# A mask made by a three-operand VectorE instruction instead of a two-scalar one

**Trace summary.** The page is one execution under the profiler, slowest core; times in us unless marked ns, Lnnn a source line. Parts: engine busy times, 40 slices in busy tenths (PEclk is TensorE's granted clock), DMA queues, the critical chain, the costliest instruction groups (busy, mean ns, idle before and its releaser), DMA issues.

```text
span 718.7 us, 17483 instructions
## 1 busy us (share of the span) xinstructions
PE 653.0 (91%) x6378; PEld 489.9 (68%) x6378; DVE 600.8 (84%) x1515; ACT 539.4 (75%) x852; POOL 512.9 (71%) x541
## 2 busy tenths in 40 slices
PE   3999799998799999999999998799999999999972
PEld 2888577776456666666666666676777777777751
DVE  4799679998778888988898886798888888888872
ACT  1555589987478777787777776588899899899882
POOL 6477559999675677767777765467776777767785
PEclk9999999999589999999999999999999999999996
DMA  9900000000000000000000000000100000100001
GB/s 255 279 3 1 2 0 1 2 1 2 0 1 2 3 1 2 1 2 1 2 2 2 2 1 2 1 2 1 31 16 16 16 17 16 31 16 16 16 16 44
DMA packets 28897, 14.91 MB, mean 21 GB/s; under 512 B 1926, under 2 KB 28812, under 8 KB 28812
## 3 DMA queue, kind: packets, MB, share of 16 engines
q1 hardware_dynamic: 25344, 12.59, 6.8%
q10 hardware_dynamic: 3468, 1.20, 0.8%
HBM read 9.59 MB, written 4.19 MB: 19 GB/s over the span
## 4 chain that ended last, share of the span: by engine, by line
PE 50%; DVE 18%; POOL 15%; issue 8%; POOLq 4%; ACT 4%; DMA 1%; DVEq 0%; ACTq 0%
PE pair L1083 15%; POOL arena L666 7%; PE pair L1269 5%; POOLq L527 4%; PE quad L1218 4%; DVE arena L993 3%; DVE nmx L999 3%; POOL yb L673 3%; POOL X L532 2%; PE quad L1136 2%; PE pair L1234 2%; PE pair L1248 2%; PE pair L1240 2%; POOL ln L526 2%; PE pair L1205 2%
## 5 line engine op out<-in xcount | busy, mean ns | idle before, releaser
L666 POOL TENSOR_TENSOR arena<-arena,nmx 128x1024 f32<-128x1024 f32 x64 | 121.3, 1896 | 74.0 <-DVE nmx L999 73.8
L644 POOL TENSOR_TENSOR arena<-arena,nmx 128x1024 f32<-128x1024 f32 x64 | 121.3, 1895 | 68.2 <-DVE nmx L1021 68.2
L1083 PE MATMUL pair<-identf,arena 128*128 128x128 f32 x1088 | 151.9, 282 | 0.9 <-DVE yb L1045 0.9
L1083 PEld LDWEIGHTS pair<-identf,arena 128*128 128x128 f32 x1088 | 118.1, 142 | 32.0 <-issue 31.0
L532 POOL TENSOR_SCALAR X<-yb,ln 128x128 f32<-128x128 f32 x256 | 113.7, 456 | 8.6 <-issue 8.6
L526 POOL TENSOR_TENSOR ln<-ln,neghalf 128x4 f32<-128x4 f32 x64 | 66.7, 1043 | 32.8 <-DVE ln L566 32.7
L792 ACT ACTIVATE arena<-quad 128x1024 f32<-128x1024 f32 x64 | 66.2, 1034 | 25.4 <-PE quad L1172 25.3
L1012 DVE TENSOR_TENSOR arena<-quad,mask 128x1024 f32<-128x1024 f32 x64 | 77.7, 1214 | 3.5 <-PE quad L1218 2.9
L1021 DVE TENSOR_REDUCE nmx<-arena 128x8 f32<-128x1024 f32 x64 | 78.0, 1218 | 1.8
L999 DVE TENSOR_REDUCE nmx<-arena 128x8 f32<-128x1024 f32 x64 | 78.0, 1218 | 1.7
L993 DVE TENSOR_TENSOR arena<-quad,arena 128x1024 f32<-128x1024 f32 x64 | 77.6, 1213 | 2.0 <-ACT arena L792 1.8
(11 more groups left out here) (190 smaller groups left out, 1431.9 us busy)
## 6 DMA issues: line engine op xcount, KB each, us to landing
X<-in_x SPq DMA_DIRECT2D x16, 256.0 KB, 5.5
arena<-in_adj SPq DMA_DIRECT2D x16, 256.0 KB, 5.6
out<-X SPq DMA_DIRECT2D x16, 256.0 KB, 2.3
nat_all<-in_L_gnn_W ACTq DMA_DIRECT2D x2, 64.0 KB, 5.3
w<-in_L_gnn_W ACTq DMA_DIRECT2D x2, 64.0 KB, 5.9
nat_all<-in_L_gnn_W_loop ACTq DMA_DIRECT2D x1, 64.0 KB, 2.7
nat_all<-in_L_gnn_Wg_loop ACTq DMA_DIRECT2D x1, 64.0 KB, 3.4
nat_all<-in_L_gnn_a ACTq DMA_DIRECT2D x1, 64.0 KB, 5.1
```

Source lines behind the costliest of these rows:

```text
L644: nc.gpsimd.tensor_tensor(v3(P2[t % 3], HEADS), v3(P2[t % 3], HEADS), nmx2[t % 2][:].unsqueeze(2).broadcast_to([128, HEADS, N]), ALU.add)\
L666: nc.gpsimd.tensor_tensor(v3(p, HEADS), v3(p, HEADS), nmx2[(t - 1) % 2][:].unsqueeze(2).broadcast_to([128, HEADS, N]), ALU.add)\
L1083: last = nc.tensor.transpose(dst[:, cols(i)], src[:, cols(i)], identf[:])
```

**Old kernel.**

| what | value |
|---|---|
| time, median of 3 runs | 723.36 us (722.78 to 723.52) |
| the profiled execution's own time | 720.54 us |
| its span | 718.7 us |
| PE busy | 653.0 us (91%) |
| DVE busy | 600.8 us (84%) |
| ACT busy | 539.4 us (75%) |
| POOL busy | 512.9 us (71%) |

**Task.**

```python
def _L2_gnn_ref(x, adjacency, Wq, bq, ...):          # H = 8 heads, D = 16
    q = heads(x @ Wq.T + bq); k = heads(x @ Wk.T + bk); v = heads(x @ Wv.T + bv)
    scores = jnp.einsum('bhnd,bhmd->bhnm', q, k) / math.sqrt(D)
    mask = adjacency[:, None, :, :] == 0
    scores = jnp.where(mask, -jnp.inf, scores)
    w = jax.nn.softmax(scores, axis=-1)
    ...
x = _layernorm(x + _L0_gnn_ref(x, nodemask, adj, ...), axis=-1)
x = _layernorm(x + _L1_gnn_ref(x, adj, ...), axis=-1)   # one head, leaky relu of the logits, elu
x = _layernorm(x + _L2_gnn_ref(x, adj, ...), axis=-1)
x = _layernorm(x + _L3_gnn_ref(x, adj, ...), axis=-1)   # 8 heads
```

**Modification.** The mask of layer 2 is computed by `scalar_tensor_tensor`, (adj == 0) * masked, where `masked` is a float32 column of -1e30 that is broadcast over the 512 columns by a stride of zero. Before, it was `tensor_scalar` with two constants. A memset of the new column is put at the start of VectorE's program. Results, order and semaphores are the same.

```diff
+        masked = sb("masked", [128, 1])
...
         @block.vector
         def _(dve):
+            nc.vector.memset(masked[:], MASKED)
             nc.vector.memset(bias3[:], 0.0).then_inc(sem("dve_set"), 1)
...
                 if real(t):
-                    nc.vector.tensor_scalar(mask2[:, bass.ts(t, W)], adj_of(t), 0.0, MASKED, ALU.is_equal, ALU.mult)\
+                    nc.vector.scalar_tensor_tensor(mask2[:, bass.ts(t, W)], adj_of(t), 0.0, masked[:].broadcast_to([128, W]), ALU.is_equal, ALU.mult)\
                       .then_inc(sem("mask2_made"), 1)
```

**After the run.** The kernel now needs 0.51% more time.

The changed kernel takes 727.28 us (median of 6 runs, 725.35 to 728.06) against 723.44 us before (722.78 to 724.23): a ratio of 1.0051, 95% interval 1.0037 to 1.0066. It is slower by about 3.8 us. Its profiled execution took 726.93 us, with a span of 725.1 us.

A forecast was written before the change was run, and what follows sets the result against it. Layer 1 was taken as held by a TensorE and ScalarE loop of 5.86 us a batch, VectorE close behind. A 0.3 us later start less 0.55 us given back, about -0.25 us, gave 723.1 us, range 722.1 to 724.2.

The forecast's parts named there:

- the price of the new mask: Layer 1 masks on VectorE: the three-operand form priced at 0.68 us, against 1.23 us at the median for the two-scalar form.
- The sign of VectorE's change: VectorE in layer 1: about 0.55 us less in a usual batch, 0.25 us more where GpSimd is idle.
- The limit of the layer: Layer 1: the 5.86 us TensorE loop stays, so little of 7 us reaches the end; 0.4 plus perhaps 0.15 us returned.
- The way to slower: Int32 source and broadcast column make the mask 1.5 us, VectorE 6.2 us a batch: 727.5 us; slower by over 0.2%: 0.07.
- The start of the layer: Layer 1 start: first two masks 0.25 and 0.14 us longer, so the first exponential starts about 0.3 us later, on the chain.
- The memset: One-column memset at the program's start: lies ahead of waits for loads; no time was added for it.

**Why the prediction was wrong.**

The prediction was 723.1 us, between 722.1 and 724.2, with 7% for slower. Measured were 727.28 us against 723.44 us.

**The main cause.** The new mask takes 1.50 us at the median instead of 1.23, because it waits for GpSimd just as the old one did and then runs at its own slower pace. Both start 0.31 us after GpSimd's residual add of 1.27 us and stand beside it for 0.95 us. After the add's end the two-scalar form needs 0.29 us and the three-operand form 0.55 us. VectorE's step grows from 6.01 to 6.28 us, further over the TensorE loop of 5.86 us. The slack is used up after five batches, the chain of waits of layer 1 moves onto VectorE, and the last eight batches take 6.27 us each. From the layer's first exponential to layer 2's first copy of x, 87.0 us have become 90.2 us. With the later start of the layer, 0.6 us (below), that comes to 3.8 us, by which the timed runs differ; this sum is an estimate from several traces.

**The step that failed: the price of the new mask.** The prediction took 0.68 us, the mean of another three-operand instruction (the elu) in the same stretch, and said that this too was measured beside GpSimd work. The 0.68 us holds only when no wait is in it. The elu starts ahead of GpSimd's subtraction, and the subtraction bears the wait, as the trace of the kernel before shows (start us, us, instruction):

```profile
133.30 0.68 DVE L970 SCALAR_TENSOR_TENSOR elu<-z,elu 128x512 f32<-128x512 f32 x1
133.46 1.42 POOL L630 TENSOR_TENSOR work<-work,nm 128x512 f32<-128x512 f32 x1 [0.29 <-DVE nm L965]
...
91.09 1.04 POOL L630 TENSOR_TENSOR work<-work,nm 128x512 f32<-128x512 f32 x1 [2.77 <-DVE nm L965]
```

Started with the elu still running the subtraction took 1.42 us, against 1.04 us with no elu beside it. The mask starts behind the add and bears the wait itself. The two-scalar mask had this written in its row, 0.41 us at the fastest and 1.23 us at the median: the 0.82 us between them is a wait that a three-operand form inherits (0.68 + 0.82 = 1.50, as measured). The Trainium skill, "SBUF — State Buffer", section "Who interferes with whom", names the rule: VectorE and GpSimd share a port pair, an instruction holds it for its whole length, and on VectorE the two-port modes need it, and so do two SBUF inputs against a GpSimd instruction that reads SBUF; whichever comes first goes first. The runs agree with the order and the length of the waits, though no trace names the port. With the add cut to 128 columns (0.46 us) the mask took 0.78 us. With a one-input form that also sums its output it took 0.68 us each time, also in the twelve steps where it started beside the full add.

**The sign of VectorE's change.** From this price came 0.55 us less per step; measured is 0.27 us more. At half width the three-operand mask took 1.24 us, the duration of the old one, and the kernel 723.16 us against 723.17. So it is the 0.27 us per mask that carry the loss inside the layer.

**The limit of the layer was read rightly.** The prediction said that VectorE was close behind a TensorE loop of 5.86 us, so that freeing it would return little. With the one-input form VectorE was freed: from the first exponential to layer 2's first copy of x the trace has 86.50 us instead of 87.03, so 0.53 us are given back where 0.55 were predicted. The time was 722.36 us against 723.17, a difference within its interval (ratio 0.9983 to 1.0015). The same reading should have warned of the other side: with 6.01 us for VectorE against 5.86 only the slack of the first batches could absorb a longer mask.

**The way to slower was named with the wrong reason.** The prediction's rival had 1.5 us for the mask, 6.2 us a step and 727.5 us, close to what came. The total agrees partly by luck: it counted fourteen batches that lose 0.3 us each, where eight lost 0.41 us each and the start of the layer added its share. And it put the 1.5 us down to the int32 source and the broadcast column. Those cost nothing beyond 0.68 us: with GpSimd idle the new mask took 0.680 us. Tied to GpSimd's add, which the wait in the old mask's row pointed to, it should have been the main case and not one of 7%.

**The start of the layer** was right in kind and too small. Predicted were 0.3 us. With the new mask and the add cut to 128 columns, a kernel whose trace has full clock there, the first exponential starts 89.91 - 79.00 = 10.91 us after TensorE's last aggregation of layer 0, against 88.45 - 78.11 = 10.34 us before the change: 0.57 us, and the chain runs through the first two masks. The step that was mis-sized is the second mask. It was taken to grow from 0.54 to 0.68 us, but starts 0.25 us before GpSimd's scalings of layer 0 end and waits for them too: it took 0.54 us before and 0.79 us in that kernel. With the one-input form, at 0.67 and 0.68 us for the first two masks, the same stretch is 88.34 - 77.84 = 10.50 us, only 0.16 us more than before. In the trace of the changed kernel the delay is hidden, since TensorE was late there itself.

**The memset** was rightly taken as free: alone it gave 723.05 us against 723.17.

**What stays open.** The profiled run of the changed kernel is 6.4 us longer in span, more than the 3.8 us of the timed runs. 2.6 us of it go with a stretch of low granted clock, 0.55 to 0.59 between 78 and 86 us, ahead of the first mask. The traces of four other kernels, two of them with the three-operand form, have full clock there, and no run tied the stretch to the change. Whether the changed kernel meets such stretches more often was not settled by its six runs, with mean clocks of 0.968 to 0.975 against 0.970 to 0.980 in 31 runs of the kernel before. With the add cut to 128 columns the kernel came out 2.6 us faster than before the change (720.59 us against 723.17), and only about 0.8 us of it is accounted for, by the shorter add at the hand-over to layer 2.

**What to carry to other kernels.**

When the same instruction has a fastest duration and a median far apart, look at what the other engines run beside the slow ones. If the gap is a wait, a replacement inherits it when it needs the same resource; price the replacement as its own run plus that gap, at the place where it will stand. A duration borrowed from another instruction is only good if both start on the same side of the other engine's work. With VectorE and GpSimd side by side, look at which starts first, and for whatever would start second prefer a form that was seen not to wait. One SBUF input alone is no sign of that: the two-scalar mask has one and waited, the one with a sum of its output has one and did not.

**What the runs showed of the hardware.**

- The wait for GpSimd is inside the instruction's own duration: VectorE shows as busy, with no idle time and no releaser. The comparison of 0.68 with 1.50 us tells it, or the start and end times of both engines: a mask that starts in the add takes the rest of the add plus 0.29 us in the two-scalar form, plus about 0.55 us in the three-operand form.
- The two-scalar form on int32 with bf16 output takes 0.41 us for 512 columns, and adding a sum of its output makes it 0.68 us and free of the wait: the slower form ends sooner beside GpSimd (0.68 against 1.24 us). The Trainium skill, "SBUF — State Buffer", section "Who interferes with whom", excepts just that form; the trace agrees in all twelve that started beside the add.
- A broadcast column with a stride of zero does not spare the wait: `scalar_tensor_tensor` with it as the second SBUF input took 1.50 us beside the add and 0.68 us with GpSimd idle, while the same instruction with its first input in PSUM kept its 0.34 us beside GpSimd's work.
